# The first units of the second attention are projected and scored inside the last chunk of the gated feed-forward

### What is the reference?

```python
x = x + _L0_ffn_ref(_layernorm(x), ...)                       # silu(w1) * w2, gelu(h1), gelu(h2), w3; hidden 512
x = x + _L1_xattn_ref(_layernorm(x), ctx_1024, ctx_1024, ...)  # q, k, v, softmax(q k / sqrt(8)) v, w_o
x = x + _L1_ffn_ref(_layernorm(x), ...)                        # relu(x W1 + b1) W2 + b2; hidden 512
```

### What was edited?

Units 0 and 1 are projected after the first and second output group of the gated feed-forward's last hidden layer. ScalarE copies them out there, and the sync engine scatters them. Unit 0's two score halves stand around the last quarter of the down projection. Unit 2 is normalised there too, and steps -5 to 0 of the attention lose what was moved, with the fills (matmuls on zeros) of steps -2 and -1. TensorE, ScalarE and VectorE programs of the gated stage now take the attention's functions as arguments, and some SBUF tiles change order so that the tiles written early lie on dead ones. The companion changes: in the second attention VectorE inverts the sums before `rest` and closes the heads before the residual; the plain feed-forward's chunk 1 is measured, normalised and turned with chunk 0 in the drain, chunk 2 is measured there too, and a bridge of 2 fills goes; its first down projection waits by quarter; the final chunk is turned back, added and stored in halves, and the next to last is turned back inside the final down projection.

```diff
-        {(-2, 0): 2, (-1, 0): 2, (-1, 1): 8, (0, 0): 2, (1, 0): 2, (1, 1): 6})
+        {(0, 0): 2, (1, 0): 2, (1, 1): 6})
...
-    BRIDGE = {N + 2: 4, N + 3: 2}
+    BRIDGE = {N + 2: 4, N + 3: 2} if gated else {N + 2: 4}
...
+    MEASURED = 0 if gated else 5
+    NORMALISED = 0 if gated else 3
+    SCORED = 0 if gated else 1
...
-                half_step(j - 2, 0, j, 1)
+                if j >= SCORED:
+                    half_step(j - 2, 0, j, 1)
...
+                if on(j + 2) and j + 2 >= READY:
+                    project(j + 2)
...
-                half_step(j - 2, 1, j + 1, 0)
+                if j + 1 >= SCORED:
+                    half_step(j - 2, 1, j + 1, 0)
...
+                if not gated and j == N + 2:
+                    front_turn_in(nc, t, front, pe, 1, 1, ps_w[:, 3 * CHUNK:4 * CHUNK], own_bank=True)
...
-                if not gated and j == N + 4:
-                    front_turn_in(nc, t, front, pe, 1, 1, ps_turn[:, :])
...
+            def first_scores(half):
+                half_step(-3 + half, 1 - half, 0, half)
...
-                if not gated and j == N + 4:
-                    front_take_in(nc, t, front, act, 1, 1, ps_turn[:, :])
+                if not gated and j == N + 3:
+                    front_take_in(nc, t, front, act, 1, 1, ps_w[:, 3 * CHUNK:4 * CHUNK])
...
+                t.gated_scalar(act, take_turned, take_qk)
                 nc.scalar.activation(t.one_exp[:, :], t.one[:, :], ACT.Exp)
...
+                if not gated:
+                    invert_sums(j - 3)
                 i = j
                 if on(i):
                     dve.wait_ge(top_split, 6 * i + 3)
...
+                if gated:
+                    invert_sums(j - 3)
+                else:
+                    close_heads(j - 3)
...
# gated feed-forward, TensorE
+                    if level == 2 and last_chunk(i) and o < 2:
+                        project(o)
...
                 for c in range(4):
+                    if final and c == 3:
+                        pe.wait_ge(act_ready[LEVELS - 1], 4 * i + 2)
+                        first_scores(0)
...
                 last.then_inc(out_done, 1)
+                if final:
+                    pe.wait_ge(act_ready[LEVELS - 1], 4 * i + 4)
+                    first_scores(1)
...
# gated feed-forward, ScalarE
+                    if level == 2 and last_chunk(i) and o < 2:
+                        take_qk(o)
...
+                if last_chunk(j):
+                    act.wait_ge(front.in_t_done, N + 1)
+                    take_turned(0)
+                    take_turned(1)
                 hidden(j, 2)
...
# gated feed-forward, VectorE
+                if last_chunk(j - 1):
+                    highest(0, 0)
+                    highest(0, 1)
                 residual(j - 1)
...
                     for o in range(4):
                         split_lo(j, 2, o)
+                        if last_chunk(j) and o < 3:
+                            measure(2 + o)
+                if last_chunk(j):
+                    normalise(2)
...
# plain feed-forward
-                    wait(pe, lo_ready, 4 * i + 4)
+                    opening = isinstance(i, int) and i == 0
+                    if not opening:
+                        wait(pe, lo_ready, 4 * i + 4)
...
+                        if opening:
+                            pe.wait_ge(lo_ready, c + 1)
+                        if final(i) and c == 2:
+                            turn_back(i - 1, u)
...
+                    for part in (slice(0, UNIT), slice(UNIT, CHUNK)) if final(i) else (slice(0, CHUNK),):
+                        nc.scalar.activation(out_t[:, s, part], bank(ps_out, s)[:, part], ACT.Identity, bias=t.b2[:, 0:1]).then_inc(out_taken, 1)
```

More of the change, by code:

```diff
@@ L432, in attention @@
         heads_out = sb("heads_out", [P, PER_TILE, P])
-        ctx_in = sb("ctx_in", [P, CTX, UNIT_TILES, P])
-        turned = sb("turned", [P, TURNED, NORMS, UNIT])
+        if gated:
+            ctx_in = sb("ctx_in", [P, CTX, UNIT_TILES, P])
+            turned = sb("turned", [P, TURNED, NORMS, UNIT])
         normed = sb("normed", [P, 2, NORMS, UNIT_TILES, P])
-        qk_t = sb("qk_t", [P, QKT, 2, UNIT])
+        if gated:
+            qk_t = sb("qk_t", [P, QKT, 2, UNIT])
         qk_sets, shift = t.qk_sets, t.shift
@@ L514, in bank_pair, with tensor_parts, project @@
             return ps_w[:, half * 1024:(half + 1) * 1024]
-        def tensor_program(pe):
+        def tensor_parts(pe):
+            def project(i):
+                if not gated:
+                    wait(pe, ctx_landed[i % CTX], landed(i, CTX, 1))
+                from_ctx = turned[:, i % TURNED, 1, :] if gated else ctx_in[:, i % CTX, :, :].rearrange("p k d -> p (k d)")
+                pe.wait_ge(turned_taken, i + 1)
+                wait(pe, qk_taken, i)
+                wait(pe, v_taken, upto(i - 1))
+                if gated:
+                    wait(pe, gate_exp_ready, upto(i - 1))
+                nc.tensor.matmul(ps_mid[:, 0:UNIT], wq, turned[:, i % TURNED, 0, :], start=True, stop=True)
+                nc.tensor.matmul(ps_mid[:, UNIT:2 * UNIT], wk, from_ctx, start=True, stop=True).then_inc(qk_done, 1)
             def half_step(turned_unit, turned_half, unit, half):
@@ L665, in step, with run, tensor_program @@
                     front_turn_in(nc, t, front, pe, 0, 0, ps_w[:, 0:CHUNK])
[L667 to L672, removed]
-                if not gated and j == N + 4:
-                    front_turn_in(nc, t, front, pe, 1, 1, ps_turn[:, :])
[L675 to L680, removed]
+                if not gated and j == N + 2:
+                    front_turn_in(nc, t, front, pe, 1, 1, ps_w[:, 3 * CHUNK:4 * CHUNK], own_bank=True)
+            def run():
+                if gated:
+                    open_tensor(nc, t, op, pe)
+                for j in range(-5, N + 5):
+                    step(j)
+                    if not gated and j >= N + 3:
+                        first_products((0, 1) if j == N + 3 else (2, 3))
+                    if gated and j == N + 2:
+                        pe.wait_ge(lo_largest, 2)
+                        nc.tensor.transpose(ps_mid[0:1, 0:P], t.lo_none[:, :], t.ident[:, :]).then_inc(lo_row_ready, 1)
+                    if gated and j == N + 3:
+                        pe.wait_ge(lo_largest, 3)
+                        t.lows_absent = pe.value_load(t.lo_bits_row[0:1, 0:1].bitcast(I32))
+            def first_scores(half):
+                half_step(-3 + half, 1 - half, 0, half)
+            return project, first_scores, run
+        def tensor_program(pe):
+            project, first_scores, run = tensor_parts(pe)
+            run()
         if gated:
@@ L684, in attention @@
         else:
[L685 removed]
+            t.second_attention = tensor_parts
         @block.scalar
@@ L693, in exps, with take_qk @@
                                      bank_pair(half), ACT.Exp).then_inc(exp_done, 1)
+            def take_qk(i):
+                if on(i):
+                    act.wait_ge(qk_done, i + 1)
+                    wait(act, shifted_done, 2 * (i - QKT + 1))
+                    for n in range(2):
+                        last = nc.scalar.activation(qk_t[:, i % QKT, n, :], ps_mid[:, n * UNIT:(n + 1) * UNIT], ACT.Identity,
+                                                    bias=t.qk_bias[:, layer, n:n + 1])
+                    last.then_inc(qk_taken, 1)
             def take_turned(i):
@@ L721, in step @@
                                          ACT.Copy).then_inc(out_t_ready, 1)
[L722 to L730, removed]
+                if j + 2 >= READY:
+                    take_qk(j + 2)
+                if gated and j + 2 == 0:
                     act.wait_ge(qk_taken, 1)
                     scatter(act, 0, range(SETS // 2, SETS))
-                if j < 0:
+                if j < 0 and j + 3 >= READY:
                     take_turned(j + 3)
@@ L857, in step @@
                 if j == N:
-                    front_power(nc, t, front, pool, 0, 0)
+                    for n in range(1 if gated else 2):
+                        front_power(nc, t, front, pool, n, n)
                 if j == N + 2:
-                    front_power(nc, t, front, pool, 1, front.slots - 1)
+                    front_power(nc, t, front, pool, 1 if gated else 2, 0)
             if gated:
@@ L873, in highest, with take_stats @@
                                         op=ALU.max, axis=AX.X).then_inc(top_ready, 1)
+            def take_stats(i):
+                wait(dve, normed_ready, i - 3 - READY)
+                for n in range(NORMS):
+                    for k in range(UNIT_TILES):
+                        src = ctx_in[:, i % CTX, k, :] if n else t.x[:, span(i * UNIT_TILES + k, P)]
+                        last = nc.vector.bn_stats(stats[:, i % UNROLL, n, k, :], src)
+                last.then_inc(stats_chain, 1)
@@ new lines, in take_moments, with normalise @@
+            def take_moments(i):
+                dve.wait_ge(stats_chain, i + 1 - READY)
```

(87 more changed lines are left out.)

107 lines of the change are left out of this document (53 added, 54 removed).

### What does the profiler show before the change?

How to read it: one execution, slowest core, us unless ns; L and a number is a source line. 1 busy time by engine, 2 the same in 40 slices (tenths; PEclk the granted TensorE clock), 3 DMA queues, 4 the chain that set the end, 5 groups by cost and what they waited for, 6 DMA issues and landing times.

```text
span 973.7 us, 33065 instructions
## 1 busy us (share of the span) xinstructions
PE 932.2 (96%) x12363; PEld 721.5 (74%) x12363; DVE 701.6 (72%) x1918; ACT 785.3 (81%) x1541; POOL 356.1 (37%) x543
## 2 busy tenths in 40 slices
PE   6999999999989999999999999899999999989997
PEld 3678778777668888878888887557777777658886
DVE  7789998887776766667667665366676765479985
ACT  7688888888778888888888887478888887758985
POOL 5889999997420000000000000254444442011110
PEclk9999999999999999999999999899999999999999
DMA  6333322211000000000000000022222221000111
GB/s 211 92 96 107 97 82 77 72 39 40 6 0 1 1 0 0 0 0 0 0 0 0 0 0 23 33 77 80 65 69 66 65 70 49 18 1 33 43 44 55
DMA packets 46548, 41.72 MB, mean 43 GB/s; under 512 B 24400, under 2 KB 32592, under 8 KB 46416
## 3 DMA queue, kind: packets, MB, share of 16 engines
q1 hardware_dynamic: 45216, 36.99, 12.4%
q10 hardware_dynamic: 1200, 2.90, 0.8%
HBM read 16.79 MB, written 4.19 MB: 22 GB/s over the span
## 4 chain that ended last, share of the span: by engine, by line
PE 79%; ACT 9%; issue 5%; DVE 4%; DMA 1%; ACTq 0%; SPq 0%; POOL 0%; DVEq 0%; POOLq 0%
PE ps_w L1070 15%; PE ps_w L1069 15%; PE ps_av L594 6%; PE ps_w L544 5%; ACT prob_t L692 4%; PE ps_w L541 3%; PE ps_mid L616 3%; PE ps_w L527 3%; PE ps_mid L617 3%; PE ps_turn L604 2%; ACT v_by_head L769 2%; PE ps_turn L631 2%; PE ps_mid L659 2%; PE p_ps_out L1068 2%; PE p_ps_out L1070 2%
## 5 line engine op out<-in xcount | busy, mean ns | idle before, releaser
L872 DVE TENSOR_REDUCE top<-ps_w 128x16 f32<-128x1024 f32 x128 | 155.9, 1218 | 78.9 <-PE ps_w L541 77.8
L1069 PE MATMUL ps_w<-g_h_lo,w_hi 128*128 128x512 f32 x512 | 206.2, 403 | 1.7 <-DVE g_h_lo L1304 1.7
L1070 PE MATMUL ps_w<-g_h_hi,w_hi 128*128 128x512 f32 x512 | 202.9, 396 | 0.0
L1304 DVE TENSOR_TENSOR g_h_lo<-g_h,g_h_hi 128x512 fp32r<-128x512 f32 x192 | 132.5, 690 | 87.3 <-ACT g_h_hi L1247 83.4
L133 POOL TENSOR_TENSOR front_rstd<-front_spread,minus_half 128x4 f32<-128x4 f32 x33 | 34.9, 1057 | 395.3 <-DVE front_spread L126 395.3
L541 PE MATMUL ps_w<-qk_sets,qk_t 32*64 32x256 f32 x2048 | 141.6, 387 | 0.1
L1247 ACT ACTIVATE g_h_hi<-g_h 128x512 fp32r<-128x512 f32 x192 | 121.3, 632 | 18.6 <-DVE g_h L1314 14.4
L692 ACT ACTIVATE prob_t<-ps_w 128x1024 f32<-128x1024 f32 x128 | 130.6, 1020 | 4.1 <-PE ps_w L544 4.0
L544 PE MATMUL ps_w<-qk_sets,qk_t 32*64 32x256 f32 x2048 | 132.6, 374 | 0.0
L1069 PEld LDWEIGHTS ps_w<-g_h_lo,w_hi 128*128 128x128 f32 x512 | 96.5, 189 | 25.2 <-DVE g_h_lo L1304 3.5
L1070 PEld LDWEIGHTS ps_w<-g_h_hi,w_hi 128*128 128x128 f32 x512 | 96.8, 189 | 21.4
(11 more groups left out here) (159 smaller groups left out, 2100.1 us busy)
## 6 DMA issues: line engine op xcount, KB each, us to landing
qk_sets<-qk_t SPq DMA_DIRECT2D x252, 64.0 KB, 1.9
ctx_in<-in_ctx SPq DMA_DIRECT2D x32, 128.0 KB, 2.9
ctx_in<-in_ctx_t SPq DMA_DIRECT2D x32, 128.0 KB, 2.4
out_x<-x_res SPq DMA_DIRECT2D x16, 256.0 KB, 2.0
x_res<-in_x SPq DMA_DIRECT2D x14, 256.0 KB, 3.2
shift<-pieces SPq DMA_DIRECT2D x128, 16.0 KB, 2.3
w_raw<-in_ff_weights SPq DMA_DIRECT2D x8, 256.0 KB, 3.2
w_raw<-in_ff_weights ACTq DMA_DIRECT2D x1, 768.0 KB, 8.5
```

The source lines that it names most:

```text
L872: nc.vector.tensor_reduce(out=top[:, i % 2, half, :], in_=bank_pair(half).rearrange("p (a q) -> p a q", q=SEQ), op=ALU.max, axis=AX.X).the ...
L1069: nc.tensor.matmul(out, w_hi, x_lo, start=first and w_lo is None, stop=False)
L1070: return nc.tensor.matmul(out, w_hi, x_hi, start=False, stop=last)
L1304: nc.vector.tensor_tensor(h_lo[level][:, o, :], h[:, o % 2, :], h_hi[level][:, o, :].bitcast(F32), ALU.subtract).then_inc(lo_ready[level], 1)
```

### How long did it take before?

| | |
|---|---|
| median of 3 runs | 972.93 us (972.12 to 976.82) |
| profiled execution, its own time | 975.65 us |
| its span | 973.7 us |
| TensorE matmul busy | 932.2 us (96%) |
| ScalarE busy | 785.3 us (81%) |
| VectorE busy | 701.6 us (72%) |
| GpSimd busy | 356.1 us (37%) |
| share of the chain that ended last | TensorE 79%, ScalarE 9%, issue 5%, VectorE 4% |
| granted clock, 600 to 610, 610 to 620, 620 to 630, 630 to 650 us | 1.00, 0.86, 0.80, 1.00 |
| granted clock, 864 to 868, 868 to 872, 872 to 876, 876 to 880 us | 1.00, 0.73, 0.84, 1.00 |

### What was expected?

TensorE sets the time in all stages but waits at the two boundaries around the second attention. Savings of 10.4 + 5.5 + 0.6 = 16.5 us give about 956.5 us, range 952.5 to 962.

### What happened to the run time?

Run time went down by 1.5%.

The changed kernel took 959.81 us (957.18 to 963.01, 4 runs) against 972.52 us of the kernel before (972.06 to 976.82, 4 runs): ratio 0.9846, 95% interval 0.9816 to 0.9877. The medians are 12.7 us apart; the ratio, which is not the quotient of the two medians, puts the gain at 15.0 us. A second comparison gave 958.49 against 975.42 us, 16.9 us apart, ratio 0.9837 (0.9792 to 0.9882). The profiled execution took 957.18 us, its span is 955.1 us.

What follows compares the result with a forecast made beforehand.

Steps and rivals of the forecast that it cites:

- The boundary: Gated feed-forward into second attention: moved work falls mostly into waits, unit 0's maxima turned near 623.3, 10.4 us saved.
- the down projection's end moves by 2 us: Gated feed-forward's last chunk: added projections and score halves put the down projection's end off by 2 us, to 618.
- The start of the plain feed-forward: Chunk 1 turned beside chunk 0: relus about 3.5 us earlier, chunk 2 near 868.5 instead of 874.02, 5.5 us saved.
- The end in halves: End of the kernel: halves shorten the last chain, whose last add took 0.69 us, by about 0.6 us.
- The new order of VectorE's work in the attention: Second attention: neutral, since `rest` waited 0.41 us for ScalarE and the reciprocal fits there.
- the feared 0.55 us a unit: Second attention: reciprocal waits for transposes, delaying rest, rounded, v in 32 units, 17.6 us, about 974 us; slower 0.02.
- The fills: Boundaries around the second attention: TensorE waits on other engines' chains and fills with matmuls on zeros; no separate size.

### Why was the prediction right, and the one step that missed?

The forecast was 956.5 us, in a range of 952.5 to 962, by a sum of 16.5 us. The kernel took 959.81 us against 972.52, 12.7 us less; the ratio 0.9846 (0.9816 to 0.9877) puts the gain at 15.0 us, and a second comparison gave 958.49 against 975.42 us, 16.9 less.

The main cause of the gain is that the first two units' projections, the copies out of PSUM and the scatters by DMA now run under the matmuls of the gated feed-forward's last chunk, and no longer one after the other in front of an idle or zero-filling TensorE. From the turn back of that stage's next to last chunk to the transpose of unit 0's maxima it took 28.38 us before and 18.46 us after. With this move alone, and everything else as before, the stretch took 18.45 us and the kernel 966.61 us against 974.54 on the same chip, 7.9 us less. Part of the gain is TensorE's clock, which was granted at 0.86 and 0.80 from 610 to 630 us before and at 1.00 after; no run separates that part.

- *The boundary, forecast at 10.4 us.* It came to 9.92 us in the first pair of traces, and to 9.1 or more over all of them (27.57 to 28.57 us in four traces without the move, 18.44 to 18.46 in four with it). The forecast put the transpose near 623.3; it stood at 623.60, with 0.60 us of a new wait behind ScalarE's table load. The estimate that the down projection's end moves by 2 us also held: its last quarter began at 615.61 and now begins at 617.33. Of the 9.9 us, 8.8 belong to the move without the scores: with the two score halves put back behind the feed-forward the stretch took 19.59 us.
- *The start of the plain feed-forward, forecast at 5.5 us.* It came to 5.69 us (15.84 to 10.15 us from the first product to chunk 2's). With this part alone the stretch took 9.94 us and the kernel 969.18 us against 974.54, 5.4 us less. The reason was as forecast: ScalarE had stood idle for 4.47 us for chunk 1's input, and behind it TensorE had waited 1.41 and 1.28 us and run at a granted clock of 0.73. With chunk 1 turned earlier, one wait of 1.00 us is left and the clock stays at 1.00.
- *The end in halves, forecast at 0.6 us.* From chunk 2 to the end of the span it is 0.53 us less in the first pair of traces (99.15 against 99.68). Over all traces it is less clear: 99.15 to 99.49 us in five with the halves, 99.44 to 99.93 in four without, 0.4 us apart in the mean.
- *The new order of VectorE's work in the attention, forecast as neutral.* This is the step that failed, in its mechanism and not in the total. The forecast looked only at whether the reciprocal fits ahead of `rest`, the VectorE step on which the scores' second pass depends; it does, and the feared 0.55 us a unit did not come. What it overlooked is that TensorE waited each step for `heads_out`, the last reader of the PSUM bank that the product with v overwrites. The row before named ScalarE's v copy as releaser, with 0.19 us of idle time, but `heads_out` had ended 0.25 us before the product began, and in the changed kernel the product begins before that copy ends. With the order alone changed, the usual step was 6.48 instead of 6.74 us, 6.4 us in 25 steps. Most of that was given back: in the four traces with the 6.48 us step the longer steps add up to 6.0 to 6.8 us, in the five with the 6.74 us step to 1.3 to 4.2 us. Over 25 steps the order alone took 1.0 us off the kernel before, and taking it out of the changed kernel added 2.9 us. In the medians neither is clear: the order alone took 972.71 us against 974.54 (ratio 0.9981, 0.9959 to 1.0002), and the changed kernel without it took 960.23 us against 958.49, less than the runs spread. Idle stretches of TensorE of 0.7 to 1.7 us, for which the profile names nothing, show in these steps in both kinds of kernel. That the slack of 0.26 us a step had hidden part of such delays fits the numbers and was not tested.
- *The fills.* The forecast took it that they stand in waits, so their removal costs nothing once work stands there. That held. The fills left out of the old kernel, with nothing moved, made it slower: 981.45 us against 974.54. The granted clock fell to 0.50, the lower level of 1.2 GHz, from 626 to 642 us, though TensorE was busy all that time, and 16 score matmuls took 1.98 instead of 1.09 us. In the traces this cost about 3 us; the rest of the loss stands in stalls without a named releaser. The Trainium skill, TensorE: Matmul & The Clock Gate, section "What's actually happening", says that "the default state is throttled, and activity releases the throttle"; the trace agrees that the clock goes down behind idle time, since it fell behind a wait of 2.84 us where the fills had been. On the release it shows more: the profile has TensorE busy for 16 us before the clock rose, during a run of six fills.

Three terms of the sum came out at 16.1 us in the first pair of traces, for 16.5 forecast, and the attention was 2.3 us shorter, which had no term. The medians are 12.7 us apart and not the 18.6 by which the spans differ, because the traced execution of before was 3.1 us above its median and that of after 2.6 us below. The three parts measured alone, the move, VectorE's order and the plain feed-forward, make the median 7.9, 1.8 and 5.4 us shorter, 15.1 us together, which lies between the two comparisons of the whole (12.7 and 16.9). Executions of the changed kernel spread over 5.8 us (957.18 to 963.01), so a single one does not tell a term of 2 us.

### What carries over to other kernels?

At the boundary between two stages, look for the serial chain of the next stage (project, copy, scatter, score) that TensorE idles or fills for, and give its pieces places between the last chunk's groups, where the engines that copy have slack; the whole chain then costs little more than its own matmuls. Fills should go only where real work takes their place: here, without either, the clock stayed low for 16 us behind a gap of 2.84 us. When an engine waits a fixed 0.2 us in each step of a pipeline, go through all the semaphores of that wait, with the last reader of the buffer that it overwrites first, because the row names only one of them; and read the gain from the step and from the sum of the steps, which here differed by a factor of 2 to 6.

### What did the runs show of the hardware?

Leaving out 12 fills, which took 4.4 us of TensorE in the trace before (1.06, 0.59 and 2.78 us), cost 6.9 us in the median, of which the slower clock accounts for about 3 us in the trace. At the granted clock of 0.50 TensorE was busy for 16 us with scores, projections, transposes and four fills, and the clock rose during six more fills; in the kernel before it rose during eight.

TensorE's stalls without a named releaser stand at fixed places of its program: two matmuls ahead of the end of one product with v (1.38, 1.10 and 1.11 us in three traces, two of the changed kernel and one with VectorE's old order), and at one transpose seven steps later (1.04, 1.31 and 0.77 us). With the move alone, where TensorE's program is the same up to there, the first took 0.56 us and the second did not occur, so this place does not always stall. In kernels whose program differs ahead of these places they stood elsewhere; with the score halves put back, the first stood one matmul later (0.83 us). The Trainium skill, Runtime: NRT & Kernel Launch, section "Instruction fetch mechanics", says that instructions are fetched in 16 KiB blocks and that the cost of crossing a block is mostly hidden. The profile's page of the changed kernel has these fetches as a queue of their own, with a size that agrees (1.49 MB in 91 packets, 16 KB each):

```profile
q8 instruction: 91, 1.49, 0.7%
```

Fixed places and varying lengths would fit a fetch that comes late, but the packets of this queue speak against it. In the changed kernel the last one ahead of each of the three stalls had ended 1.7, 2.1 and 2.3 us before TensorE fell idle, and the next began 2.3, 2.1 and 2.4 us after it went on. In all ten stalls of 0.7 us or more in the three traces none was under way, and the next began 1.3 to 2.6 us behind the stall. So the stalls stand at much the same place between two fetches, but none ended with the arrival of one; their cause stays open.
